# Fetching a graph network's edge rows during the sort and storing them in sorted order

## The edit

GpSimd fetches the rows of `x` at both ends of the edges during `prepare`, in the order of the input: 40 tiles of 125 edges, source row and destination row side by side in one buffer of a ring of six, two indirect DMAs a tile. The tiles 0 to 11 come before the gathers from the table `tab`, 12 to 23 after them and before the `pow`, the rest after the `pow`. SP stores every tile plainly to `XO`, loads it back later, and GpSimd scatters it to the rows' ranks in `XS` by 40 indirect DMAs, once the ranks are there. The stage ends when all scatters have landed. In the ten score turns SP loads `ms` and `ow` plainly from `XS`; GpSimd keeps the fetches of `own`. The store of `tab` moves from SP's queue to that of ScalarE.

```diff
         keyrow = [sb(f"keyrow{i}", [R, E], I32) for i in range(2)]
         key, scaled, hi, lo = (sb(n, [R, 2, TILES]) for n in ("key", "scaled", "hi", "lo"))
         hiB, loB = sb("hiB", [R, 2, TILES], BF16), sb("loB", [R, 2, TILES], BF16)
-        keyU = sb("keyU", [R, TILES], U32)
+        keyU, rankU = sb("keyU", [R, 2, TILES], U32), sb("rankU", [R, TILES], U32)
+        XB, EARLY, MIDDLE = 6, 12, 24
+        xb = [sb(f"xb{i}", [R, 2 * D]) for i in range(XB)]
+        s_xg, s_xo, s_xl, s_xs = ([sem(f"{n}{i}") for i in range(XB)] for n in ("s_xg", "s_xo", "s_xl", "s_xs"))
+        s_rank = sem("s_rank")
         count, countB = sb("count", [R, LO]), sb("countB", [R, LO], BF16)
         tri, below, identB = sb("tri", [R, R]), sb("below", [R, R]), sb("identB", [R, R], BF16)
         order, node = sb("order", [R, TILES]), sb("node", [R, LO])
...
                 e.dma_start(inI[:, i, :], keys[i].rearrange("(t p) -> t p", p=R)).then_inc(s_in, 16)
             for i in range(2):
                 e.dma_start(keyrow[i][:], keys[i].unsqueeze(0).broadcast_to([R, E])).then_inc(s_krow, 16)
-            e.wait_ge(s_tab, 1)
-            e.dma_start(S["tab"].rearrange("(p a) w -> p a w", p=R), tabS[:]).then_inc(s_tabD, 16)
+            for t in range(TILES):
+                e.wait_ge(s_xg[t % XB], 32 * (t // XB + 1))
+                e.dma_start(S["XO"][t * R:(t + 1) * R, :], xb[t % XB][:]).then_inc(s_xo[t % XB], 16)
+            for t in range(TILES):
+                e.wait_ge(s_xo[t % XB], 16 * (t // XB + 1))
+                if t < XB:
+                    e.wait_ge(s_xo[t], 16 * ((TILES - 1 - t) // XB + 1))
+                else:
+                    e.wait_ge(s_xs[t % XB], 16 * (t // XB))
+                e.dma_start(xb[t % XB][:], S["XO"][t * R:(t + 1) * R, :]).then_inc(s_xl[t % XB], 16)
             e.wait_ge(s_zero, 1)
             for i in range(2):
                 e.dma_start(S["seg"][i:i + 1, 0:1], zero[0:1, :]).then_inc(s_seg, 16)
...
             e.dma_start(S["list"].rearrange("(t p) o -> t (p o)", p=R), listT[:]).then_inc(s_listD, 16)
             e.wait_ge(s_seg, 128)
             e.wait_ge(s_listD, 16)
+            for i in range(XB):
+                e.wait_ge(s_xs[i], 16 * ((TILES - 1 - i) // XB + 1))
 
         @block.gpsimd
         def _(e):
...
             e.drain()
             e.sem_inc(s_const, 1)
             e.wait_ge(s_key, 1)
+
+            def ends(first, after):
+                for t in range(first, after):
+                    if t >= XB:
+                        e.wait_ge(s_xo[t % XB], 16 * (t // XB))
+                    for i in range(2):
+                        e.indirect_dma_start(xb[t % XB][:, i * D:(i + 1) * D], None, A["x"],
+                                             bass.IndirectOffsetOnAxis(ap=keyU[:, 1 - i, t:t + 1], axis=0))\
+                            .then_inc(s_xg[t % XB], 16)
+            ends(0, EARLY)
             e.wait_ge(s_tabD, 16)
             for t in range(TILES):
                 e.indirect_dma_start(gotS[:, t, :], None, S["tab"],
-                                     bass.IndirectOffsetOnAxis(ap=keyU[:, t:t + 1], axis=0)).then_inc(s_got, 16)
+                                     bass.IndirectOffsetOnAxis(ap=keyU[:, 1, t:t + 1], axis=0)).then_inc(s_got, 16)
+            ends(EARLY, MIDDLE)
             e.wait_ge(s_deg, 1)
             e.tensor_tensor(dinv[:], deg[:], half[:], ALU.pow).then_inc(s_dinv, 1)
+            ends(MIDDLE, TILES)
+            e.wait_ge(s_rank, 1)
+            for t in range(TILES):
+                e.wait_ge(s_xl[t % XB], 16 * (t // XB + 1))
+                e.indirect_dma_start(S["XS"], bass.IndirectOffsetOnAxis(ap=rankU[:, t:t + 1], axis=0),
+                                     xb[t % XB][:], None).then_inc(s_xs[t % XB], 16)
 
         @block.tensor
         def _(e):
...
 
         @block.scalar
         def _(e):
+            e.wait_ge(s_tab, 1)
+            e.dma_start(S["tab"].rearrange("(p a) w -> p a w", p=R), tabS[:]).then_inc(s_tabD, 16)
             for t in range(TILES):
                 e.wait_ge(s_hi, t + 1)
                 if t >= 2:
...
             e.wait_ge(s_turned, 1)
             e.tensor_copy(key[:].rearrange("p a t -> p (a t)"), pL[0:R, 0, 0:2 * TILES])
             e.drain()
-            e.tensor_copy(keyU[:], key[:, 1, :]).then_inc(s_key, 1)
+            e.tensor_copy(keyU[:], key[:]).then_inc(s_key, 1)
             e.tensor_scalar(scaled[:], key[:], 1.0 / LO, -(LO - 1) / (2.0 * LO), ALU.mult, ALU.add)
             e.drain()
             e.tensor_scalar(scaled[:], scaled[:], MAGIC, None, ALU.add)
...
                                            accum_out=gotD[:, w, t:t + 1])
                 e.drain().then_inc(s_found, 1)
             e.tensor_tensor(rank[:], first[:], tie[:], ALU.add)
+            e.drain()
+            e.tensor_copy(rankU[:], rank[:, 0, :])
+            e.drain().then_inc(s_rank, 1)
             e.wait_ge(s_got, 16 * TILES)
             e.tensor_scalar(deg[:, 0, :], gotS[:, :, 2], 1.0, None, ALU.add)
             e.tensor_scalar(deg[:, 1, :], gotD[:, 2, :], 1.0, None, ALU.add)
...
     OWN, YS = 4, 3
     owned = [(r % (2 * half) // OWN + 1) * (16 * J if layer(r) == 0 else 32) for r in range(ROWS)]
     stored = [32 * (r // YS + 1) for r in range(ROWS)]
-    fetched = [(s % half // 2 + 1) * (16 * J if s < half else 32) for s in range(2 * half)]
 
 
 
...
         nm = [sb(f"nm{i}", [R, J]) for i in range(2)]
         s_mr, s_nm = ([sem(f"{n}{i}") for i in range(2)] for n in ("s_mr", "s_nm"))
         s_own, s_line, s_io = ([sem(f"{n}{i}") for i in range(OWN)] for n in ("s_own", "s_line", "s_io"))
-        s_ms, s_im = ([sem(f"{n}{i}") for i in range(3)] for n in ("s_ms", "s_im"))
-        s_ow, s_x1, s_ie, s_ea = ([sem(f"{n}{i}") for i in range(2)] for n in ("s_ow", "s_x1", "s_ie", "s_ea"))
+        s_ms, s_im, s_xs = ([sem(f"{n}{i}") for i in range(3)] for n in ("s_ms", "s_im", "s_xs"))
+        s_x1, s_ie, s_ea = ([sem(f"{n}{i}") for i in range(2)] for n in ("s_x1", "s_ie", "s_ea"))
         s_st = [sem(f"s_st{i}") for i in range(YS)]
         s_seg, s_sg, s_bv, s_Tm, s_To, s_V, s_q, s_k, s_v, s_al, s_pr, s_ea_, s_ed = (sem(n) for n in (
             "s_seg", "s_sg", "s_bv", "s_Tm", "s_To", "s_V", "s_q", "s_k", "s_v", "s_al", "s_pr", "s_emA", "s_emD"))
...
             return r % half + half * layer(r) + 1
 
         def score_nth(q):
-            return sum(1 for s in range(2 * half) if score_use(s) <= q and score_use(s) % 3 == q % 3)
+
+            first = q - q % (2 * half)
+            return sum(1 for c in range(first, q + 1) if c % 3 == q % 3)
 
         def own_there(e, r):
             e.wait_ge((s_own if layer(r) == 0 else s_line)[r % OWN], owned[r])
...
                     e.wait_ge(s_st[before_it % YS], stored[before_it])
                     move(e, own[r % OWN], rows_of(S["X1"], stored_row(r)), s_line[r % OWN])
                 s = score_in.get(k + 2)
+                if s is not None and s < half:
+                    if s >= 3:
+                        e.wait_ge(s_Tm, s - 2)
+                    move(e, ms[s % 3], rows_of(S["XS"][:, 0:D], s), s_xs[s % 3])
+                    if s >= 2:
+                        e.wait_ge(s_Tm, s - 1)
+                    move(e, ow[s % 2], rows_of(S["XS"][:, D:2 * D], s), s_x1[s % 2])
                 if s is not None and s >= half:
                     e.wait_ge(s_Tm, score_use(s - 2) + 1)
                     e.wait_ge(s_st[s % YS], stored[s])
...
                 if rp is not None:
                     ln_pool(e, K, LA[rp % 2], rp // 2 + 1)
                 s = score_in.get(k + 2)
-                if s is not None:
+                if s is not None and s >= half:
                     q = score_use(s)
-                    if q >= 3:
-                        e.wait_ge(s_Tm, q - 2)
+                    e.wait_ge(s_Tm, q - 2)
                     if s == half:
                         for i in range(YS):
                             e.wait_ge(s_st[i], max(stored[c] for c in range(2 * half) if c % YS == i))
-                    fetch(A["x"] if s < half else S["X1"], K["srcU0" if s < half else "m1s"], s % half, im[q % 3],
-                          ms[q % 3], s_im[q % 3], score_nth(q), s_ms[q % 3])
-                if s is not None:
-                    if s >= 2:
-                        e.wait_ge(s_Tm, score_use(s - 2) + 1)
-                    if s < half:
-                        fetch(A["x"], K["dstU0"], s, ie[s % 2], ow[s % 2], s_ie[s % 2], s // 2 + 1, s_ow[s % 2])
-                    else:
-                        e.wait_ge(s_free, 2 * half)
-                        fetch(A["edge_attr_64"], K["ordU"], s % half, ie[s % 2], ea[s % 2], s_ie[s % 2], s // 2 + 1,
-                              s_ea[s % 2])
+                    fetch(S["X1"], K["m1s"], s % half, im[q % 3], ms[q % 3], s_im[q % 3], score_nth(q), s_ms[q % 3])
+                if s is not None and s >= half:
+                    e.wait_ge(s_Tm, score_use(s - 2) + 1)
```

(8 more changed lines are left out.)

## The program it belongs to

```python
edge_index = jnp.stack([src, dst])                       # 5000 edges
x = _layernorm(x + _L0_gnn_ref(x, edge_index, ...))      # x: 20000 x 256
...
def _L0_gnn_ref(x, edge_index, Wq, bq, Wk, bk, Wv, bv, Wskip, bskip, gamma, beta_ln):
    src, dst = edge_index[0], edge_index[1]
    q = (x @ Wq + bq).reshape(N, H, C)
    k = (x @ Wk + bk).reshape(N, H, C)
    v = (x @ Wv + bv).reshape(N, H, C)
    alpha = jnp.einsum('ehc,ehc->eh', q[dst], k[src]) * scale
    m = jax.ops.segment_max(alpha, dst, num_segments=N)
    a = jnp.exp(alpha - m[dst])
    denom = jax.ops.segment_sum(a, dst, num_segments=N)
    a = a / (denom[dst] + 1e-16)
    agg = jax.ops.segment_sum(a[:, :, None] * v[src], dst, num_segments=N)
    out = agg.reshape(N, D) + (x @ Wskip + bskip)
    ...
```

## Where the time went without the edit

| | |
|---|---|
| profiled execution, its own time | 3749.31 us |
| its span in the trace | 3747.5 us |
| TensorE busy | 2907.6 us (78%) |
| VectorE busy | 2080.1 us (56%) |
| GpSimd busy | 2000.3 us (53%) |
| granted TensorE clock, mean of the span | 0.853 |
| software DMA queue (the indirect transfers) | 117120 packets, 115.20 MB |
| queue of the SP engine and of the ACT engine together | 185892 packets, 206.50 MB |

### Profiler output for the unedited kernel

How to read it: one execution, slowest core, us unless ns; L and a number is a source line. 1 busy time by engine, 2 the same in 40 slices (tenths; PEclk the granted TensorE clock), 3 DMA queues, 4 the chain that set the end, 5 groups by cost and what they waited for, 6 DMA issues and landing times. The chain is left out here.

```text
span 3747.5 us, 37706 instructions
## 1 busy us (share of the span) xinstructions
PE 2907.6 (78%) x11677; PEld 1991.5 (53%) x11677; DVE 2080.1 (56%) x4927; ACT 899.7 (24%) x1497; POOL 2000.3 (53%) x2034
## 2 busy tenths in 40 slices
PE   2765699999999958865396856888897899999421
PEld 2444465566555536645285645776654455666211
DVE  3886666666667412578824972654462441255364
ACT  0100222222222212222231112222332332222221
POOL 0511677777776437745583238834576641023486
PEclk7988899999999978877676557999998999999755
DMA  3000010011000012312342227664565765234443
GB/s 126 10 1 13 17 23 21 21 24 23 20 22 17 14 46 75 86 52 67 106 111 51 58 68 220 185 191 132 154 151 166 208 185 145 80 106 124 122 123 89
DMA packets 303166, 323.61 MB, mean 86 GB/s; under 512 B 99697, under 2 KB 254360, under 8 KB 302378
## 3 DMA queue, kind: packets, MB, share of 16 engines
q0 software_dynamic: 117120, 115.20, 12.6%
q1 hardware_dynamic: 111832, 124.56, 12.2%
q10 hardware_dynamic: 74060, 81.94, 7.4%
HBM read 197.20 MB, written 123.30 MB: 86 GB/s over the span
## 5 line engine op out<-in xcount | busy, mean ns | idle before, releaser
L55 PE MATMUL l_ring<-l_owT,k_W 128*128 128x500 f32 x640 | 275.0, 588 | 11.1 <-DVE l_owT L2168 11.1
L304 PE MATMUL dense_ring<-dense_g,k_W 128*128 128x500 f32 x640 | 271.5, 582 | 0.0
L2154 DVE TENSOR_TENSOR_SCAN l_agg<-l_seg,l_carry,l_ring 128x500 f32<-128x500 bf16 x140 | 167.0, 1241 | 144.7 <-PE l_ring L1995 135.7
L1995 PE MATMUL l_ring<-k_ident,l_ms 125*128 125x125 f32 x560 | 88.8, 313 | 199.7 <-DVE l_ms L2141 193.6
L1916 POOL DMA_INDIRECT l_ow<-X,l_io x160 | 205.1, 1282 | 50.2 <-issue 35.3
L55 PEld LDWEIGHTS l_ring<-l_owT,k_W 128*128 128x128 f32 x640 | 121.4, 192 | 151.5 <-issue 139.5
L304 PEld LDWEIGHTS dense_ring<-dense_g,k_W 128*128 128x128 f32 x640 | 121.6, 190 | 139.0 <-issue 138.0
L1995 PEld LDWEIGHTS l_ring<-k_ident,l_ms 125*128 125x128 f32 x560 | 75.2, 163 | 219.6 <-DVE l_ms L2141 203.5
L370 ACT ACTIVATE dense_g<-dense_ring,k_b 128x500 f32<-128x500 f32 x160 | 108.2, 676 | 344.9 <-PE dense_ring L304 344.6
L2078 ACT ACTIVATE l_owT<-l_ring 128x500 f32<-128x500 f32 x180 | 94.7, 585 | 383.1 <-PE l_ring L1983 378.9
L1983 PE MATMUL l_ring<-k_ident,l_ow 125*128 125x125 f32 x880 | 122.8, 290 | 74.1 <-DMA l_ow<-X,l_io 72.1
(11 more groups left out here) (440 smaller groups left out, 7269.5 us busy)
## 6 DMA issues: line engine op xcount, KB each, us to landing
X<-l_y ACTq DMA_DIRECT2D x40, 448.0 KB
H<-l_y ACTq DMA_DIRECT2D x40, 448.0 KB
l_ow<-H SPq DMA_DIRECT2D x40, 448.0 KB
G<-l_y ACTq DMA_DIRECT2D x20, 896.0 KB
l_ow<-G SPq DMA_DIRECT2D x20, 896.0 KB
l_own<-X SPq DMA_DIRECT2D x20, 448.0 KB
X2s<-l_ow SPq DMA_DIRECT2D x20, 448.0 KB
l_res<-X2s SPq DMA_DIRECT2D x20, 448.0 KB
```

The costliest lines, as they stand in the source:

```text
L55: mm = e.matmul(out, w[:, k, m * P:(m + 1) * P], xT[:, k, :], start=first and k == 0, stop=last and k == blocks - 1)
L304: mm = e.matmul(ring[:, slot[n], 0:C], wt[:, k, m * P:(m + 1) * P], xin[:, k, :], start=k == 0, stop=k == nb - 1)
L1995: mm = e.transpose(bank((n, "m", b))[:, j * R:(j + 1) * R], rows(ms[q % 3], n)[:, j, b * P:(b + 1) * P], K["ident"][0:R, 0:R])
L2154: e.tensor_tensor_scan(a[:, b, :], sg[:, c * C:(c + 1) * C], bank((n, "m", b))[:, 0:C], carry[:, b:b + 1], ALU.mult, ALU.add).then_inc(s_e ...
```

## A guess before measuring

The prediction took GpSimd's issuing of indirect DMAs as the limit in the ten score turns. Minus 40 us there plus 18 us of delay in prepare gave about 22 us less: 3726 us, range 3700 to 3758.

## Measured

Slower: a run takes 1.3% more time than it did.

The changed kernel takes 3794.59 us (median of 4 runs, 3788.85 to 3802.01) against 3744.47 us of the kernel before in the same comparison. The ratio is 1.0131, with a 95% interval of 1.011 to 1.0153: slower by 1.3%.

A forecast was written before the change was run, and what follows sets the result against it.

The forecast's parts named there:

- The score turns: In the ten score turns, plain loads by SP end TensorE's waits for source and destination rows: 40 us less, 32 to 48.
- a better clock: In the ten score turns, a TensorE that rests less may get a better clock; no separate size given.
- The delay of prepare: In prepare, the added fetches and scatters on GpSimd delay the end by 8 to 28 us, likeliest 18.
- The first fetches: Before the table gathers: 24 fetches take 36 us, stop after tile 5 if stores are held up; gathers some 18 us later.
- The `pow`: In prepare, 24 fetches fill a 31 us hole with 36 us: pow 5 us later, about 23 if stores are held up.
- VectorE's last part: At the end of prepare, it needs the pow and so follows its delay of 5 or about 23 us.
- The last 32 fetches: In prepare after the pow, 32 fetches take 48 us of GpSimd, at about 1.51 us each.
- The scatters: In prepare after the pow, 40 scatters take 60 us, or 80 to 90 us if each tile's reload sets the pace.
- the right way to be slower: In prepare, a slow store, reload and scatter ring: prepare ends near 405 us, whole about 3768 us; chance of slower 0.12.
- Its sign for that: In prepare, the store, reload and scatter ring takes over 3 us a tile.

## Review

### Why the prediction was wrong

**The main cause.** The kernel got slower because `prepare`, the stage that sorts the edges, ends 86.5 us later (the next stage starts at 432.9 in place of 346.4 us), while the ten score turns, in which TensorE computes the edges' scores from the fetched rows, gain only 41.3 us. More than half of the delay, 45.5 us, is the reload of every tile from `XO`, the buffer in memory that it was first stored to, in front of its scatter: with the reloads left out the next stage starts at 387.4 us, and the kernel takes 3745.5 us, a ratio of 0.9988 to the kernel before. The other 41.0 us remain without the reload, and VectorE alone would bring nearly all of them: its part of `prepare` ends at 380.3 us there, 38.0 us later than before. It gets the result of the `pow`, a GpSimd instruction that now stands behind new fetches, 28 us later, and it takes 10 us longer from there on, beside GpSimd's transfers (why was not tested).

**The score turns: right in size, in part by luck.** The prediction took 40 us (32 to 48) off the ten score turns, as the sum of TensorE's waits for the rows of both ends; a better clock was named beside it, without a price. The trace gives 41.3 us, and with the plain loads alone, and `prepare` left as it was, the kernel took 3703.96 us, 46 us less than before. But the waits did not end: 11.9 of 40.4 us are left, so they gave 28.5 us. The rest came from TensorE's clock. In the kernel before, eight transposes behind a wait of 3.7 us took 1.93 us, at a granted clock of 0.50, the lower of its two levels; eight without a wait took 1.05 us, at 1.00. Over the turns the granted clock rose from 0.88 to 0.99. What was left of the waits and what the clock gave back nearly cancel.

**The delay of prepare: the failed term.** The prediction took 8 to 28 us, likeliest 18; 86.5 us were measured. It laid the new work out in the right order, but priced it by GpSimd's issue time, 1.51 us an indirect DMA, with a higher price for the ring of reload and scatter that was still too low. What the transfers take to land ahead of the scatters, and what VectorE and GpSimd cost each other, it put at nothing. Its parts:

- *The first fetches.* It was said that they would stop after the sixth tile behind the key rows, and that the gathers from the table would start some 18 us late. They stop, for 28.6 us, and the gathers start 20.9 us late (126.6 in place of 105.7 us). The size was right, the reason at most in part: it was that the stores stand behind the key rows in SP's queue, but with the key rows loaded from ScalarE's queue the fetches still waited 22.8 us for stores, in place of 29.0 us, and the kernel still took 3796 us. The fetches themselves, which are not in SP's queue, took a median of 17.2 us to land beside the key rows, where such fetches took 3.9 us in the next stage. The page "DMA: Bandwidth & Descriptors" of the Trainium skill, section "Issuing engines are not separate DMA queues", says that transfers from all issuing engines run on the same 16 DMA engines; that the fetches were slow beside loads from another queue agrees.
- *The `pow`.* Expected 5 to 23 us late, it starts 25.9 us late (225.7 in place of 199.9 us). VectorE's last part, which needs it, was said to follow; it ends 31.1 us late (373.4 in place of 342.3 us). That alone is more than the whole delay of the forecast.
- *The last 32 fetches.* Priced at 48 us, by 1.51 us each; they took 67 us (239.1 to 306.2). The rest of VectorE's work ran beside them, and the fetches issued in the middle of its large products took up to 3.5 us in place of 1.21 us.
- *The start of the scatters.* Not priced. After the last fetch GpSimd idles 13.0 us: that tile has to land and to be stored, since SP asks for the first reload only behind the 40th store, and then the reload has to land.
- *The scatters.* Priced at 60 us, or 80 to 90 us if the reload sets the pace; they took 108 us (319.2 to 427.1), 2.74 us apart, and the stage ends 5.8 us behind the last one. This is the largest error. Nine buffers in place of six left them 2.66 us apart, the reload cut into two transfers 2.47 us, both together 2.28 us, and no reload 1.75 us. So the reload of 125 rows and the six-buffer round trip limit at nearly the same pace. With both widened something else limits at 2.28 us, probably the traffic on the DMA engines, 78% busy there; that is not shown. How much each holds at each moment stays open.

The prediction had named the right way to be slower, a ring of store, reload and scatter that takes too long, and put it at 405 us for the end of `prepare`, and with a chance of 0.12. Its sign for that, over 3 us a tile, did not come: the ring ran at 2.74 us, and `prepare` ended still later, because the scatters started only at 319.2 us. GpSimd's three idle holes of before add up to 210 us, the new issues to 181 us, but in this order the scatters run after all the fetches, though their ranks were written at 200 us, and 38 of the 40 wait for a reload, 70.0 us in all. An order that scatters the tiles fetched after that moment straight from their buffers, without store and reload, was not tried. Even without the reload `prepare` ends 41.0 us late, which cancels the gain; the change had to be nearly free in `prepare` to be worth making.

### What to carry to other kernels

Work that is moved into an idle stretch of an engine costs nothing only if its order allows it to run there: lay the moved pieces out one after the other, with the landing of each transfer, and see where the last one ends and who waits behind it. Here the fetches in front of one GpSimd instruction held up VectorE by more than 24 us. A detour through memory (store, reload, scatter) is priced by the transfer's own pace and by the ring's round trip, not by the engine's issue time, and widening one of two limits that lie side by side shows little: here the ratio to the kernel before went from 1.0131 to 1.0092 or 1.0081 with one of them, and to 1.0043 with both. And look at what the transfers meet: here large loads in the same microseconds stopped a ring of six buffers for 28.6 us.

### What the runs showed of the hardware

In this trace an indirect DMA that GpSimd began while VectorE multiplied two large tiles in SBUF did not get on until that product ended. The timeline of the changed kernel, GpSimd and then VectorE:

```profile
244.74 3.52 POOL L673 DMA_INDIRECT prep_xb<-in_x_dram,prep_keyU  x1 [0.31 <-issue]
...
250.15 3.51 POOL L673 DMA_INDIRECT prep_xb<-in_x_dram,prep_keyU  x1 [0.30 <-issue]
```

```profile
243.27 3.90 DVE L924 TENSOR_TENSOR prep_keyrow<-prep_ohRh,prep_pay 125x3600 f32<-125x3600 f32 x1
...
248.67 3.90 DVE L924 TENSOR_TENSOR prep_keyrow<-prep_ohRh,prep_pay 125x3600 f32<-125x3600 f32 x1
```

The product ends at 247.17 and 252.57 us, the indirect DMAs at 248.26 and 253.66 us: both times 1.09 us later, where one alone takes 1.21 us. One that began at 248.57 us, just before the second product, took only 1.27 us. The last 32 fetches lost some 19 us in this way (67 in place of 48 us). The page "SBUF — State Buffer" of the Trainium skill, section "Who interferes with whom", says that a VectorE instruction with two SBUF inputs contends with a GpSimd instruction that reads SBUF; this trace agrees, if the indirect DMA, whose offsets lie in SBUF, counts as one. The same section of that page, "SBUF — State Buffer" of the Trainium skill, says that a probe saw no such stall of DMA under `tensor_tensor`; here the fetches took 3.5 us under one.

Loads onto 125 rows kept the DMA engines busy to a third only. While the two key rows moved alone in the kernel before, the mean busy share of the 16 engines (tenths, 40 slices of 50 to 380 us) was three tenths:

```profile
DMA  0333321000000000000000000000000000002010
```

The page "DMA: Bandwidth & Descriptors", section "Why a DMA increments its semaphore by 16 and not by 1", of the Trainium skill says that a transfer uses the largest number of engines up to 16 that divides the slowest dimension of both its sides, which makes five for 125 rows; five of 16 are 0.31, which fits that row. The row is a mean, so it does not show which engines were busy.

A wait of TensorE cost more than its length. In the score turns of the kernel before, eight transposes behind a wait of 3.7 us for fetched rows took 1.93 us, at a granted clock of 0.50, and 1.05 us without a wait, at 1.00.
